# RMS weight folded into the matrices instead of the rows, in a mixture-of-experts kernel

### What does this kernel compute?

```python
x = _rmsnorm(hidden_states, rms_w).reshape(-1, Hh)      # rows * rsqrt(mean square) * rms_w
logits = x.astype(jnp.float32) @ gate_w.astype(jnp.float32).T   # 64 experts, the best 2 are taken
...
buf = jnp.zeros((E, CAP + 1, Hh), x.dtype).at[se, pos_c].set(x[tok])   # CAP = 256 rows each
gu = jnp.einsum('ech,ehf->ecf', xb, w13)                # w13: 64 x 256 x 256
g, u = jnp.split(gu, 2, axis=-1)
hact = jax.nn.silu(g) * u
yb = jnp.einsum('eci,eih->ech', hact, w2)
...
shared = jax.nn.silu(x @ sw_gate) * (x @ sw_up) @ sw_down
out = (moe_out + shared).reshape(B, S, Hh) + residual
```

### Which lines change?

The rows `xn` are stored and turned as ScalarE writes them. The weight goes into the matrices: into `gate` once, into `sw_gate` and `sw_up` once in the first dispatch (the final stage did so before), and into `w13` of each expert, in the rounding and the subtraction that were there before. Those become two instructions each, one for each half of the contracted dimension, since the weight is a value for each partition. GpSimd's product `weigh` is gone from both dispatches. The loads of `rms_w` change from a broadcast row to two tiles of 128x2.

```diff
@@ dispatch
             load_x(0)
-            sp.dma_start(rms_w[:, :], w["rms_w"].partition_broadcast(P)).then_inc(rows_w, 16)
             sp.dma_start(gate_rows[:, :], w["gate_w"]).then_inc(rows_w, 16)
+            sp.dma_start(rms_column[:, :], w["rms_w"].rearrange("(k p) -> p k", p=P), allow_slow_non_contiguous=True).then_inc(rows_w, 16)
+            sp.dma_start(home.rms_pairs[:, :], w["rms_w"].rearrange("(p k) -> p k", k=KD)).then_inc(rows_w, 16)
...
-            def weigh(g):
-                pool.wait_ge(normed, g + 1)
-                rows_n = xn[g % RN][:, :, :]
-                pool.tensor_tensor(rows_n, rows_n, rms_w[:, :].unsqueeze(1).broadcast_to([P, GT, D]), ALU.mult).then_inc(weighed, 1)
...
                 if g + 3 < GROUPS:
                     roots(g + 3)
-                if g + 2 < GROUPS:
-                    weigh(g + 2)
                 if g:
                     add_shared(g - 1)
...
             normalise(0)
             act.wait_ge(gate_turned, 1)
-            act.activation(gate[:, :, :], ps_t[0][:, 0:KD * EXPERTS].rearrange("p (k e) -> p k e", k=KD), ACT.Copy).then_inc(gate_ready, 1)
+            act.wait_ge(rows_w, 16 * 3)
+            for k in range(KD):
+                act.activation(gate[:, k, :], ps_t[0][:, k * EXPERTS:(k + 1) * EXPERTS], ACT.Copy, scale=rms_column[:, k:k + 1]).then_inc(gate_ready, 1)
+            act.wait_ge(sw_loaded, 16 * 3)
+            for wt in (sw_gate, sw_up):
+                for k in range(KD):
+                    act.activation(wt[:, k, :], wt[:, k, :], ACT.Copy, scale=rms_column[:, k:k + 1]).then_inc(sw_weighed, 1)
             normalise(1)
...
             def turn(g):
-                pe.wait_ge(weighed, g + 1)
+                pe.wait_ge(normed, g + 1)
@@ experts (the same in the second expert stage)
-                act.activation(w13_hi[e % F][:, :, :], w13[e % R][:, :, :], ACT.Copy).then_inc(w_rounded, 1)
+                for k in range(KD):
+                    last = act.activation(w13_hi[e % F][:, k, :], w13[e % R][:, k, :], ACT.Copy, scale=home.rms_pairs[:, k:k + 1])
+                last.then_inc(w_rounded, 1)
...
-                dve.tensor_tensor(w13_lo[e % F][:, :, :], w13[e % R][:, :, :], w13_hi[e % F][:, :, :].bitcast(fp32), ALU.subtract).then_inc(w_split, 1)
+                for k in range(KD):
+                    last = dve.scalar_tensor_tensor(w13_lo[e % F][:, k, :], w13[e % R][:, k, :], home.rms_pairs[:, k:k + 1], w13_hi[e % F][:, k, :].bitcast(fp32), ALU.mult, ALU.subtract)
+                last.then_inc(w_split, 1)
@@ attention_to_end
-            def weigh(h):
-                pool.wait_ge(normed, GT * (h + 1))
-                pool.tensor_tensor(xn_of(h), xn_of(h), rms_w[:, :].unsqueeze(1).broadcast_to([P, GT, D]), ALU.mult).then_inc(weighed, 1)
...
                 pool.wait_ge(slots_ready, 4 * (h + 1))
-                pool.wait_ge(weighed, h + 1)
+                pool.wait_ge(normed, GT * (h + 1))
...
-            weigh(last - 1)
             counts(last - 1)
             scatter_rows(last - 1, 0, 6)
             out_roots(last)
             scatter_rows(last - 1, 6, 8)
-            weigh(last)
```

More of the change, by code:

```diff
@@ L143, in dispatch @@
         sb, ps, sem = kit.sb, kit.ps, kit.sem
-        gate, rms_w = home.gate, home.rms_w
+        gate, rms_column = home.gate, home.rms_column
         sw_gate, sw_up = sb("sw_gate", [P, KD, INNER]), sb("sw_up", [P, KD, INNER])
@@ L189, in dispatch @@
         bn_done, aggr_done, under_ready, rooted, scales_ready = sem("bn_done"), sem("aggr_done"), sem("under_ready"), sem("rooted"), sem("scales_ready")
-        based, normed, weighed = sem("based"), sem("normed"), sem("weighed")
+        based, normed, sw_weighed = sem("based"), sem("normed"), sem("sw_weighed")
         turned, xn_t_ready = sem("turned"), sem("xn_t_ready")
@@ L212, in store_xn @@
             def store_xn(g):
-                sp.wait_ge(weighed, g + 1)
+                sp.wait_ge(normed, g + 1)
                 sp.dma_start(rows(xn_d, g), xn[g % RN][:, :, :]).then_inc(xn_stored[g % RN], 16)
@@ L280, in _ @@
             pool.memset(before[0][:, 0, :], 0.0).then_inc(carried, 1)
-            pool.wait_ge(rows_w, 16 * 2)
             roots(0)
             roots(1)
-            weigh(0)
             roots(2)
-            weigh(1)
             for g in range(GROUPS):
@@ L551, in lists @@
                 last.then_inc(lists_added, 1)
-            pe.wait_ge(rows_w, 16 * 2)
+            pe.wait_ge(rows_w, 16 * 3)
             for k in range(KD):
@@ L558, in _ @@
             pe.matmul(ps_list_flat, zeros[:, 0:P], zeros[:, :], start=True, stop=False)
-            pe.wait_ge(gate_ready, 1)
+            pe.wait_ge(gate_ready, KD)
             turn(0)
             pe.wait_ge(sw_loaded, 16 * 3)
+            pe.wait_ge(sw_weighed, 2 * KD)
             for g in range(GROUPS):
@@ L695, in _ @@
             if home:
-                act.wait_ge(home.b_loaded, 16 * 9)
+                act.wait_ge(home.b_loaded, 16 * 8)
         @block.vector
@@ L781, with __init__ @@
     ROOM = 2048
-    def __init__(self, nc, ctx, outer, w, rms_w, rms_in):
-        self.kit, self.w, self.rms_in = Kit(nc, ctx, outer, "home"), w, rms_in
+    def __init__(self, nc, ctx, outer, w):
+        self.kit, self.w = Kit(nc, ctx, outer, "home"), w
         sb, sem = self.kit.sb, self.kit.sem
@@ L788, in __init__ @@
         self.b2 = sb("b2", [P, 2, KD])
-        self.gate, self.rms_w, self.rms_column = sb("gate", [P, KD, EXPERTS]), rms_w, sb("rms_column", [P, KD])
+        self.gate, self.rms_column, self.rms_pairs = sb("gate", [P, KD, EXPERTS]), sb("rms_column", [P, KD]), sb("rms_pairs", [P, KD])
         self.g_row, self.b_row, self.b2_row = sb("g_row", [P, D]), sb("b_row", [P, D]), sb("b2_row", [P, D])
@@ L804, in load @@
             sp.dma_start(self.b2[:, s, :], w[name + "_b2"].rearrange("(k p) -> p k", p=P), allow_slow_non_contiguous=True).then_inc(self.b_loaded, 16)
-        sp.dma_start(self.rms_column[:, :], self.rms_in.rearrange("(k p) -> p k", p=P), allow_slow_non_contiguous=True).then_inc(self.b_loaded, 16)
         for row, name in ((self.g_row, "ln_g"), (self.b_row, "ln_b"), (self.b2_row, "fm_b2")):
@@ L908, in attention_to_end @@
         affine, gap_all = routing["affine"], routing["gap"]
-        gate, rms_w = home.gate, home.rms_w
+        gate = home.gate
         xn = sb("xn", [P, GT, D])
@@ L990, in attention_to_end @@
         x_ready = sem("x_ready")
-        normed, based, weighed, x_turned = sem("normed"), sem("based"), sem("weighed"), sem("x_turned")
+        normed, based, x_turned = sem("normed"), sem("based"), sem("x_turned")
         max_done, index_done, gap_done, expert_done = sem("max_done"), sem("index_done"), sem("gap_done"), sem("expert_done")
@@ L1244, in _ @@
                     scales(j - 1, p_stats, p_mv[:, :, 1], p_eps, p_r1, p_scales, True)
-                if h >= 0:
-                    weigh(h)
                 if j + 2 < HALVES:
@@ L1380, in round_weights @@
                     act.wait_ge(gate_up_ready, e - EF + 1)
-                act.activation(w13_hi[e % EF], e_w13[e % WR], ACT.Copy).then_inc(we_rounded, 1)
+                for k in range(KD):
+                    last = act.activation(w13_hi[e % EF][:, k, :], e_w13[e % WR][:, k, :], ACT.Copy, scale=home.rms_pairs[:, k:k + 1])
+                last.then_inc(we_rounded, 1)
             def round_rows(e):
@@ L1803, in split_weights @@
                     dve.wait_ge(gate_up_ready, e - EF + 1)
-                dve.tensor_tensor(w13_lo[e % EF], e_w13[e % WR], w13_hi[e % EF].bitcast(fp32), ALU.subtract).then_inc(we_split, 1)
+                for k in range(KD):
+                    last = dve.scalar_tensor_tensor(w13_lo[e % EF][:, k, :], e_w13[e % WR][:, k, :], home.rms_pairs[:, k:k + 1], w13_hi[e % EF][:, k, :].bitcast(fp32), ALU.mult, ALU.subtract)
+                last.then_inc(we_split, 1)
             def split_rows(e):
@@ L1951, in turn_x @@
             def turn_x(j, emptied, count):
-                pe.wait_ge(weighed, j - 1)
+                pe.wait_ge(normed, GT * (j - 1))
                 for k in range(KD):
@@ L2240, in build @@
                    "halves": kit.sb("halves", [P, TILES, 2]), "affine": affine, "gap": kit.sb("gap", [P, TILES])}
-        rms_w = kit.sb("rms_w", [P, D])
         x_rows = x.rearrange("b s d -> (b s) d")
@@ L2244, in build @@
         with ExitStack() as held:
-            home = Home(nc, held, signals, aw, rms_w, w["rms_w"])
+            home = Home(nc, held, signals, aw)
             signals.keep()
```

### What did one profiled run look like?

One profiled execution on the slowest core, in us unless ns is written; L12 is line 12 of the kernel. 1 busy time (PEld: TensorE's weight loads), 2 busy tenths in 40 slices (PEclk: granted clock), 3 DMA queues, 4 the chain that ended last, 5 costly groups with the idle time before them and its releaser, 6 DMA issues.

```text
span 2221.5 us, 32395 instructions
## 1 busy us (share of the span) xinstructions
PE 1977.3 (89%) x11044; PEld 1675.4 (75%) x11044; DVE 1323.2 (60%) x3515; ACT 1085.6 (49%) x1988; POOL 1103.5 (50%) x1202
## 2 busy tenths in 40 slices
PE   5886889679999999999999999999999963888986
PEld 4665888658888888888888888888888853787753
DVE  6996555356476576576576575575575452544467
ACT  6774666434454454454454354354454432555652
POOL 5665667453245545545545645645625325555500
PEclk9998999879999999999999999999999986999999
DMA  8433888792022121121121210110100203888777
GB/s 273 143 105 129 266 263 279 245 295 67 3 95 62 35 95 57 39 95 33 64 91 34 68 48 22 46 44 24 48 10 20 86 24 90 272 265 278 255 248 246
DMA packets 236406, 270.06 MB, mean 122 GB/s; under 512 B 25490, under 2 KB 186323, under 8 KB 236243
## 3 DMA queue, kind: packets, MB, share of 16 engines
q1 hardware_dynamic: 199122, 192.40, 27.6%
q0 software_dynamic: 28672, 67.22, 9.4%
q10 hardware_dynamic: 8448, 8.39, 1.2%
HBM read 150.35 MB, written 117.57 MB: 121 GB/s over the span
## 4 chain that ended last, share of the span: by engine, by line
PE 60%; DVE 8%; issue 5%; ACT 4%; POOL 1%; another core or an unknown queue 1%; DMA 0%; ACTq 0%; SPq 0%; DVEq 0%; POOLq 0%
PE attention_ring L1916 19%; PE attention_acc L1946 13%; PE attention_acc L1936 7%; DVE attention_hid_l L1658 2%; PE attention_work L1989 2%; PE attention_work L2022 2%; PE attention_acc L2129 2%; PE attention_work L2026 2%; PE attention_ring L2155 2%; PE attention_work L2006 2%; PE attention_ring L2119 2%; PE attention_acc L2119 2%; PE attention_work L1904 1%; PE attention_work L1963 1%; PE attention_ring L2106 1%
## 5 line engine op out<-in xcount | busy, mean ns | idle before, releaser
L1658 DVE TENSOR_TENSOR attention_hid_l<-attention_gelu,attention_hid_h 128x512 fp32r<-128x512 f32 x384 | 284.8, 742 | 500.5 <-ACT attention_gelu L1303 324.1
L1300 ACT ACTIVATE attention_hid_h<-attention_ring,home_b 128x512 fp32r<-128x512 f32 x384 | 264.3, 688 | 568.0 <-PE attention_ring L1916 478.7
L1303 ACT ACTIVATE attention_gelu<-attention_ring,home_b 128x512 f32<-128x512 f32 x384 | 261.8, 682 | 0.0
L1946 PE MATMUL attention_acc<-attention_hid_h,home_w_h 128*128 128x512 f32 x512 | 202.7, 396 | 21.1 <-DVE home_room L1684 18.8
L1916 PE MATMUL attention_ring<-attention_n_t_h,home_w_h 128*128 128x512 f32 x512 | 205.3, 401 | 1.4 <-DVE attention_n_t_l L1650 1.4
L1916 PE MATMUL attention_ring<-attention_n_t_h,home_w_l 128*128 128x512 f32 x512 | 200.9, 392 | 0.0
L1916 PE MATMUL attention_ring<-attention_n_t_l,home_w_h 128*128 128x512 f32 x512 | 200.6, 392 | 0.0
L1946 PE MATMUL attention_acc<-attention_hid_l,home_w_h 128*128 128x512 f32 x512 | 199.6, 390 | 0.0
L1946 PE MATMUL attention_acc<-attention_hid_h,home_w_l 128*128 128x512 f32 x512 | 199.4, 389 | 0.0
L1147 POOL DMA_INDIRECT home_room<-expert_rows,routing_slots x128 | 135.8, 1061 | 101.2 <-issue 56.4
L1280 POOL DMA_INDIRECT token_rows<-home_room,attention_gelu x128 | 125.6, 981 | 104.2 <-ACT home_room L1399 61.0
(11 more groups left out here) (277 smaller groups left out, 5249.1 us busy)
## 6 DMA issues: line engine op xcount, KB each, us to landing
experts_w<-in_L_ffn_w SPq DMA_DIRECT2D x64, 256.0 KB
expert_rows<-experts_y SPq DMA_DIRECT2D x64, 256.0 KB
slot_rows<-const_zeros SPq DMA_DIRECT2D x16, 1024.0 KB
token_rows<-const_zeros SPq DMA_DIRECT2D x16, 1024.0 KB
home_room<-in_L_ffn_w SPq DMA_DIRECT2D x64, 256.0 KB
home_room<-slot_rows SPq DMA_DIRECT2D x64, 256.0 KB
final_y_rows<-token_rows SPq DMA_DIRECT2D x32, 512.0 KB, 6.2
dispatch_x_in<-in_L_attn_x SPq DMA_DIRECT2D x16, 512.0 KB, 7.4
```

Source lines behind the costliest of these rows:

```text
L1300: act.activation(hid[n % PARTS][0][:, :], ring[n % RING][:, :], ACT.Gelu, bias=b1[:, m, c:c + 1])
L1303: act.activation(gelu[n % GELUS][:, :], ring[n % RING][:, :], ACT.Gelu, bias=b1[:, m, c:c + 1]).then_inc(ring_free, 1)
L1658: dve.tensor_tensor(hid[n % PARTS][1][:, :], gelu[n % GELUS][:, :], hid[n % PARTS][0][:, :].bitcast(fp32), ALU.subtract).then_inc(hid_read ...
L1946: last = pe.matmul(acc[e % 3][:, :], w2[m][wp][:, c, k * P:(k + 1) * P], hid[s][xp][:, :], start=(c == 0 and q == 0), stop=(c == FC - 1 an ...
```

### What were the times without the change?

| what | value |
|---|---|
| median of three runs | 2220.84 us (2214.13 to 2221.83) |
| profiled execution: its time, its span | 2224.37 us, 2221.5 us |
| mean granted TensorE clock, of full speed | 0.962 |
| busy in the span: TensorE, VectorE, ScalarE, GpSimd | 89%, 60%, 49%, 50% |
| 60 to 100 us (first dispatch), of 40 us: TensorE, VectorE, ScalarE, GpSimd | 35.23, 38.93, 29.27, 28.23 us |
| 300 to 400 us (first expert stage), of 100 us: the same | 90.29, 60.09, 65.39, 69.20 us; DMA share 0.87, 275 GB/s |
| 600 to 1000 us (attention), of 400 us: the same | 394.56, 252.39, 190.12, 207.52 us |
| 1900 to 2000 us (second expert stage), of 100 us: the same | 85.75, 49.66, 55.73, 58.03 us; DMA share 0.82 |

### What was predicted before the run?

It took VectorE stalling beside GpSimd to bound the first dispatch and TensorE, 98% busy, attention; the expert stages pay. About 14 us less and 12 more, rounded towards the gain, gave 2216 us, range 2199 to 2243.

### Faster or slower?

Change in run time: +0.49%.

The changed kernel takes 2233.79 us, median of 28 runs (2216.76 to 2242.12), beside 2221.99 us for the kernel before (28 runs, 2214.13 to 2233.67). The ratio is 1.0049, 95% interval 1.0033 to 1.0065: about 11 us slower. The forecast was 2216 us.

A forecast was written before the change was run, and what follows sets the result against it.

The forecast's parts named there:

- should hide more: Final sum: 14 us less and 12 more, rounded in favour of the gain because DMA should hide more, to 2216 us.
- Most of it is hidden: Expert stages: of 0.7 us chain growth most is hidden; charged 0.06 us per expert and stage, 8 us.
- one closed path: Expert stages: path closes over two experts, about 5.9 us after the change against 6.6 us that two experts take.
- The forecast's own strongest case against itself: Expert stages: split on TensorE's path, half of 0.7 us on each of 128, 45 us; about 2251 us; slower 0.28.
- The stall stays and only moves up: First dispatch: VectorE's small steps still stall beside GpSimd's addition; gain 0.6 us per group, 9 us, plus 1 at start.
- the margin: First dispatch without the product: addition can start at about 98.6, VectorE reaches its small steps only at 98.9.
- Attention, 4 us forecast: Attention: 14 products less beside busy TensorE give perhaps 2 us; the last, on the chain of waits, gives 2.35 us.

### Why was the prediction wrong?

**The main cause.** The kernel got slower because rounding and subtracting the expert matrices in two scaled instructions each costs more than leaving out the product of the rows gives in timed runs. With the new matrix instructions alone the old kernel takes 2241.26 us in place of 2220.17, 21 us more (ratio 1.0094, interval 1.0074 to 1.0114). With everything changed but them it takes 2214.23 us, 6 us less (0.9971, 0.9956 to 0.9986). Together that is 15 us more; measured were 11. The forecast had 12 us more for the one and 14 us less for the other, so it was wrong on both sides, 9 us on the first and 8 on the second. It then took 2216 for a sum of 2219 because DMA "should hide more"; no row stood behind those 3 us.

**"Most of it is hidden": this step failed.** The forecast charged the expert stages 8 us, 0.06 for each expert and stage, since the path over two experts would take 5.9 us of the 6.6 that two experts have, and 4 us for six matrices of the attention block, which no run separates. The price of the instructions was, if anything, set too high: two roundings take 0.91 us (1.1 was forecast), two subtractions 0.89 (0.9), the chain grows by 0.5 us where 0.7 was forecast. What was wrong was the share hidden. It was read off one closed path, as if an engine that is busy 65% of the time had room. Over both stages the new instructions add 31 us of ScalarE's busy time (289.1 against 257.9) and 28 of VectorE's (257.6 against 229.3), and 21 us come back in the time, about a third of the sum. Single parts gave a third to a half, each with an error of 6 to 8 us:

- two roundings for one add 32 us of ScalarE (289.2 against 257.2) and cost 14;
- two subtractions for one add 18 us of VectorE (248.2 against 229.8) and cost 10;
- a ScalarE copy that nobody waits for adds 22 us of ScalarE and costs 11.

Handing the rounded halves on early, which shortens the chain by 0.3 us and takes no busy time away, changed nothing that can be told (ratio 0.9980, interval 0.9958 to 1.0001, beside 0.9988, 0.9973 to 1.0002, for the same kernel without it). Lengthening the chain by 0.59 us with no instruction added cost 14 to 17 us, so both count. The forecast's own strongest case against itself, half of the chain's growth on each of 128 experts, pointed the right way but asked for 45 us.

**"The stall stays and only moves up": near in size for the slow rhythm, wrong in kind.** The step says that VectorE's small steps, which stand still beside GpSimd's addition of the shared rows, would go on doing so without the product. 9 us were forecast for the groups of the dispatch (0.6 us each) and 1 us for its start. With the product put back there alone the changed kernel takes 2237.57 us (1.0076) against 1.0049 without it, about 6 us, with overlapping intervals. But the stall isn't bound to stay. The trace has groups of 9.03 us, in which VectorE's step takes 0.15 us, and groups of 10.40 us, in which it takes 2.32 us beside GpSimd's addition; it was caught when the two had drifted together by some 0.01 us a group. The kernel before has groups of 10.93 us: against the slow rhythm that is 0.53 us, close to the forecast's 0.6, and it comes from another stall than the forecast's, a VectorE step of 0.68 us beside the product that now takes 0.16. When the addition is made to wait for the small steps, the dispatch is 21 us shorter than before in the trace, and the timed kernel goes from ratio 1.0049 to 0.9988, 13.5 us. The forecast saw the margin, 0.3 us between 98.6 and 98.9, took it for the outcome, and gave the other outcome no price. It also read the period as 11.2 us from one interval; the others are 10.93.

**The profiled run misled, if read alone.** It took 2210.02 us, 24 us less than the median of the timed ones. Its dispatch ran mostly in the fast rhythm and ended 16.5 us early. That the timed runs are mostly in the slow rhythm is inferred, not seen in a trace: the ordering, with its period of 9.25 us, gave them 13.5 us, where 1.15 us less in each of 13 groups would be 15; and of all 32 executions on record six took 2210 to 2218 us and the others 2223 to 2242.

**Attention, 4 us forecast: not shown.** GpSimd's 2.35 us did leave the chain before the last router products. But from the attention block's first gather to its last router product the traces take 1408.3 and 1412.3 us with the product there, and from 1400.8 to 1413.2 us in the six without it. That scatter hides any gain of this size. With the dispatch ordered and the matrices whole the ratio is 0.9877, 27 us on another chip, of which the dispatch has about 21; whether the rest is attention's isn't shown.

**Open.** Why a third to a half of the added busy time returns isn't resolved. In the traces that differ in the matrices alone, TensorE's named waits for the split matrices in the first stage go from 16.0 to 21.4 us while the stage grows by 8.7, and TensorE's own busy time for the same products from 190.7 to 195.2 us. The price of the matrices isn't one number either: 17 us in the changed kernel, 21 in the kernel before, 24 with the dispatch ordered.

### What carries over to other kernels?

Work moved from an engine that has time onto two that are "65% busy" wasn't hidden here, where they serve a fixed order of short steps: in such a loop charge a third to a half of the added busy time unless a run shows less. In this kernel taking busy time off paid, and shortening the chain alone didn't. Where tiny VectorE steps and a long GpSimd instruction can start within a few hundredths of a microsecond of each other, make the order certain with a wait, and don't trust a single trace for which side they fall on.

### What did the runs show of the hardware?

- A VectorE step of 128x4 with two inputs in SBUF takes 0.15 us alone and 2.31 us when GpSimd's 128x1024 product or sum is already running; it is held until the end of that instruction. VectorE's 128x512 product with one input in PSUM takes 0.68 us beside GpSimd's product (at 97.53 us before) as well as without it (at 117.00 after). A 128x4 step with one input (98.84 us above) was held too, for 0.68 us in place of 0.16, until GpSimd's product ended. The Trainium skill, "GPSIMD Engine Reference", section "Specifications", says that GpSimd shares its SBUF interfaces with VectorE and contends with instructions that have two SBUF inputs or run in a mode that uses two ports; the traces agree for the steps with two inputs, and show that one tiny step waits as long as GpSimd's instruction still runs. Whether the step with one input ran in such a mode they don't show.
- A step that starts 0.02 or 0.03 us after GpSimd's addition isn't held, one that starts 0.04 us after it is (118.45, 109.42 and 127.50 us above; the times are given to 0.01 us).
- Several rhythms of one loop can follow each other within one execution: 9.03 us for eight groups, then 10.40 us for three.
